# A decoder layer on eight cores: a float32 inverse and mixing, norm vectors spread by TensorE, separate buffers for the spectra, a new order on GpSimd, weights laid out by partition

**Trace summary.** The page is one execution under the profiler, slowest core; times in us unless marked ns, Lnnn a source line. Parts: engine busy times, 40 slices in busy tenths (PEclk is TensorE's granted clock), DMA queues, the critical chain, the costliest instruction groups (busy, mean ns, idle before and its releaser), DMA issues.

```text
span 206.8 us, 2905 instructions; the slowest of 8 cores (202.0 to 206.8 us)
## 1 busy us (share of the span) xinstructions
PE 187.1 (90%) x1062; PEld 157.6 (76%) x1062; DVE 152.5 (74%) x292; ACT 117.6 (57%) x192; POOL 81.2 (39%) x62
## 2 busy tenths in 40 slices
PE   6878979979899998999999999899999999999950
PEld 4655867878688896978799989767788877878940
DVE  2077998899868999997883762479898784576664
ACT  3285557954985103524768994665977739912320
POOL 2004668996948469401110000622786710012221
PEclk9999999999999999999999999999999999999996
DMA  5999999700037969999000000000000000001111
GB/s 139 224 319 171 265 351 315 263 33 2 0 101 158 149 146 206 226 193 349 5 3 0 2 0 3 0 0 0 0 6 0 0 0 0 3 0 51 51 46 57
DMA packets 12558, 19.84 MB, mean 96 GB/s; under 512 B 2688, under 2 KB 4928, under 8 KB 12544
## 3 DMA queue, kind: packets, MB, share of 16 engines
q1 hardware_dynamic: 12304, 19.53, 36.3%
q10 hardware_dynamic: 144, 0.10, 0.2%
q0 software_dynamic: 96, 0.03, 0.1%
HBM read 18.58 MB, written 1.05 MB: 95 GB/s over the span
## 4 chain that ended last, share of the span: by engine, by line
PE 54%; DVE 19%; DMA 10%; SPq 6%; ACT 5%; issue 5%; POOLq 0%; POOL 0%; DVEq 0%; ACTq 0%
PE bank L849 32%; PE bank L1015 11%; DMA wq_raw<-in_L_xattn_wq_dram 10%; PE bank L839 7%; PE bank L978 3%; DVE ctx_hl L1247 2%; DVE pr L1386 1%; SPq L360 1%; DVE fx L1247 1%; DVE tix L1371 1%; SPq L354 1%; ACT wq L530 1%; DVE hot L1389 1%; DVE hot L1378 1%; DVE mix L1392 1%
## 5 line engine op out<-in xcount | busy, mean ns | idle before, releaser
L440 POOL TENSOR_TENSOR dec_lo<-dec_raw,dec_hi 128x2048 fp32r<-128x2048 f32 x2 | 9.2, 4606 | 31.1 <-DVE act L1247 23.4
L1015 PE MATMUL bank<-gT,enc_hi 128*128 128x256 f32 (+1 forms) x104 | 18.7, 310 | 0.3 <-ACT gT L530 0.3
L431 POOL TENSOR_TENSOR rstd<-var,mhalf 128x1 f32<-128x1 f32 x8 | 4.4, 550 | 33.3 <-DVE var L1575 33.3
L1015 PEld LDWEIGHTS bank<-gT,enc_hi 128*128 128x128 f32 x104 | 14.9, 191 | 1.4 <-DVE x L1409 0.6
L1247 DVE TENSOR_TENSOR act<-sig,act 128x512 fp32r<-128x512 f32 (+1 forms) x11 | 7.1, 642 | 11.5 <-ACT sig L737 11.4
L849 PE MATMUL bank<-k,e1b 128*128 128x512 f32 (+1 forms) x36 | 13.4, 380 | 0.5 <-DVE k L1502 0.5
L839 PE MATMUL bank<-wk,fx 128*128 128x512 f32 x48 | 11.7, 395 | 2.0 <-POOL wk L440 1.1
L1539 DVE SCALAR_TENSOR_TENSOR eh<-bank,eh 128x512 fp32r<-128x512 f32 x16 | 10.7, 685 | 3.5 <-ACT eh L765 3.4
L849 PE MATMUL bank<-k,e1a 128*128 128x512 f32 (+1 forms) x36 | 12.9, 367 | 0.0
L1539 DVE SCALAR_TENSOR_TENSOR act<-bank,act 128x512 fp32r<-128x512 f32 x16 | 10.9, 689 | 2.4 <-ACT act L765 2.3
L427 POOL TENSOR_TENSOR rstd<-var,mhalf 128x2 f32<-128x2 f32 x6 | 4.6, 763 | 19.5 <-DVE var L1282 19.4
(11 more groups left out here) (240 smaller groups left out, 551.2 us busy)
## 6 DMA issues: line engine op xcount, KB each, us to landing
enc_raw<-in_L_ffn_enc_w_dram SPq DMA_DIRECT2D x2, 1024.0 KB, 14.8
e1a_raw<-in_L_ffn_e_w_dram SPq DMA_DIRECT2D x2, 1024.0 KB, 12.0
dec_raw<-in_L_ffn_dec_w_dram SPq DMA_DIRECT2D x2, 1024.0 KB, 15.3
cin<-in_ctx_dram SPq DMA_DIRECT2D x2, 512.0 KB, 14.4
wk_raw<-in_L_xattn_wk_dram SPq DMA_DIRECT2D x1, 1024.0 KB, 13.5
wv_raw<-in_L_xattn_wv_dram SPq DMA_DIRECT2D x1, 1024.0 KB, 18.9
wq_raw<-in_L_xattn_wq_dram SPq DMA_DIRECT2D x1, 1024.0 KB, 19.7
wo_raw<-in_L_xattn_wo_dram SPq DMA_DIRECT2D x1, 1024.0 KB, 16.5
```

What stands on the lines that cost most here:

```text
L431: nc.gpsimd.tensor_tensor(rstd2[:, k, i:i + 1], var2[:, k, i:i + 1], mhalf[:, 0:1], ALU.pow).then_inc(s["rstd2"], 1)
L440: nc.gpsimd.tensor_tensor(lo, raw, hi, ALU.subtract).then_inc(s["pool_lo"], 1)
L1015: mm = nc.tensor.matmul(enc_bank(k, tokens)[:, tokens], enc[i][:, c, here], gT[:, j, c, tokens], start=(i, j, c) == (0, 0, 0), stop=j == 1 ...
```

**Old kernel.**

| what | value |
| --- | --- |
| runs | 207.38, 209.18, 226.12 us |
| the profiled execution, its own time | 208.57 us |
| its span on the slowest core (core 3) | 206.8 us |
| spans of the 8 cores | 202.0 to 206.8 us |
| granted TensorE clock, mean of each core | 0.974 to 0.993 |
| TensorE products busy | 187.1 us, 90% of the span |
| TensorE weight loads busy | 157.6 us, 76% |
| VectorE busy | 152.5 us, 74% |
| ScalarE busy | 117.6 us, 57% |
| GpSimd busy | 81.2 us, 39% |
| HBM read, written | 18.58 MB, 1.05 MB |
| chain that ended last, by engine | PE 54%, DVE 19%, DMA 10%, SPq 6%, ACT 5%, issue 5% |

**Reference program.**

```python
# 1. state space layer
xp = x @ Wp + bp
lam = sigmoid(log_neg_lambdas)
h[t] = lam * h[t - 1] + xp[t] * B_param            # a scan along the tokens
z = (h @ C_param per head) @ Wo + bo + x
x1 = layernorm(x + layernorm(z) * ln_gamma + ln_beta)

# 2. autocorrelation attention, 16 heads of 32 features
Q, K, V = x1 @ wq, ctx @ wk, ctx @ wv              # heads x features x tokens
corr = irfft(rfft(Q) * conj(rfft(K)))              # along the tokens
top_vals, top_idx = top_k(corr, 5)
w = softmax(top_vals)
out = sum_i w[i] * V[(t - top_idx[i]) % 32]        # rolls the 32 features of a head
x2 = layernorm(x1 + out @ wo)

# 3. feed forward with a mixture of 8 experts of which 2 count
cont = sigmoid(x2 @ enc_w + enc_b) @ s2c_w + s2c_b
moe = sum of two experts of relu(cont @ e_w1 + e_b1) @ e_w2 + e_b2
dec = sigmoid(sigmoid(moe @ c2s_w + c2s_b) @ dec_w + dec_b)
result = layernorm(x2 + layernorm(dec) * ln_g + ln_b)
```

**Patch.**

- The inverse transform and the mixing of the values take plain float32 operands (`prod`, `idft`, `vT`, `bd`): one product each where there were three, and no parts are made of them. `bd` has one buffer per sequence.
- The norm's gamma and beta arrive as one row and TensorE spreads them over the partitions by a product with ones; ScalarE copies them out. GpSimd clears the row buffers ahead of the loads.
- The spectra of keys and of queries have a buffer each (`fxk`, `fxq`) in place of one (`fx`); the scan's input is written to PSUM, one place per sequence.
- GpSimd, ScalarE and VectorE have new orders of their lists.
- The second sequence's context also comes already transposed from HBM, so its transposes on TensorE are left out.
- The first keys are computed for both halves side by side, the first queries with their passes in another order. The warming products ahead of the first projection are 5 in place of 12.
- Eight weights are laid out in HBM by partition, so each partition reads one run.

```diff
-WARM = (5, 12)
+WARM = (5, 5)
...
+def turned(ctx):
+    return ctx.reshape(B_ALL, S, C, P).transpose(0, 3, 2, 1)
+def by_partition(w):
+    return w.reshape(-1, P, w.shape[-1]).transpose(1, 0, 2)
...
-        w2, bo_raw, u, h, hs, xb = at("w2", 6144, 2, D, dt=F32R), at("bo_raw", 44032, D), at("u", 7168, S), at("h", 7424, S), at("hs", 7680, 2, S, dt=F32R), at("xb", 8192, 2, TT, D)
+        w2, bo_raw, ln_row, h, hs, xb = at("w2", 6144, 2, D, dt=F32R), at("bo_raw", 44032, D), at("ln_row", 44544, 2 * D), at("h", 7424, S), at("hs", 7680, 2, S, dt=F32R), at("xb", 8192, 2, TT, D)
-        fx = at("fx", 22528, 2, C, 2 * P, dt=F32R)
+        fxk, fxq = at("fxk", 22528, 2, C, 2 * P, dt=F32R), at("fxq", 31744, 2, C, 2 * P, dt=F32R)
-        prod, spec = at("prod", 29696, 4, D), at("spec", 31744, 2, 2, D, dt=F32R)
+        prod = at("prod", 29696, 4, D)
-        dft, idft = at("dft", 33792, 2, TT, S, dt=F32R), at("idft", 34816, 2, 2 * S, dt=F32R)
+        dft, idft = at("dft", 33792, 2, TT, S, dt=F32R), at("idft", 34816, 2 * S)
-        vT = at("vT", 44032, 2, C, S, dt=F32R)
+        vT = at("vT", 44032, C, S)
-        cin1, bds, ms = at("cin1", 46080, TT, D), at("bds", 46080, 2, C, P, dt=F32R), at("ms", 46080, 2, G, dt=F32R)
+        cin1, bd0, bd1, ms = at("cin1", 46080, TT, D), at("bd0", 46080, C, HB, DH), at("bd1", 46080 + D, C, HB, DH), at("ms", 46080, 2, G, dt=F32R)
+        cT_raw = at("cT_raw", 16384 + C * S, C, S)
...
-        s2cd, e2d = dram3(t["L0_ffn_s2c_w"]), t["L0_ffn_e_w2"].rearrange("e (q p) d -> p (e q) d", p=P)
-        encd, decd = dram3(t["L0_ffn_enc_w"]), dram3(t["L0_ffn_dec_w"])
+        s2cd, e2d = t["L0_ffn_s2c_w"], t["L0_ffn_e_w2"].rearrange("e (q p) d -> p (e q) d", p=P)
+        encd, decd = t["L0_ffn_enc_w"], t["L0_ffn_dec_w"]
         e1d = t["L0_ffn_e_w1"].rearrange("e d h -> d e h")
         experts = lambda ap: ap.rearrange("p (e h) -> p e h", e=NE)
...
                 sp.dma_start(xin[0][:, 1], xv[0][:, 1]).then_inc(s["x_in0_last"], 16)
-                sp.dma_start(wp_raw, dram3(t["L0_attn_Wp"])).then_inc(s["wp_in"], 16)
+                sp.dma_start(wp_raw, t["L0_attn_Wp"]).then_inc(s["wp_in"], 16)
+                sp.wait_ge(s["row_cleared"], 2)
+                sp.dma_start(ln_row[0:1, :], t["attn_ln"].partition_broadcast(1)).then_inc(s["ln_in"], 16)
+                for i, row in enumerate((0, 32)):
+                    sp.dma_start(bo_raw[row:row + 1, :], t["bo_rows"][i:i + 1]).then_inc(s["bo_in"], 16)
                 sp.dma_start(c_diag, t["c_diag"]).then_inc(s["cdiag_in"], 16)
                 sp.dma_start(w2_raw, t["L0_attn_Wo"]).then_inc(s["w2_in"], 16)
                 sp.dma_start(cin[0], cv[0]).then_inc(s["c_in0"], 16)
-                sp.dma_start(bo_raw[lower, :], t["bo_rows"]).then_inc(s["bo_in"], 16)
-                sp.dma_start(beta, t["attn_ln"][D:].partition_broadcast(P)).then_inc(s["beta_in"], 16)
                 sp.dma_start(flat(dft_raw), t["dft"]).then_inc(s["dft_in"], 16)
                 sp.dma_start(xin[1], xv[1]).then_inc(s["x_in1"], 16)
-                sp.dma_start(wk_raw, dram3(t["L0_xattn_wk"])).then_inc(s["wk_in"], 16)
-                sp.dma_start(gamma, t["attn_ln"][0:D].partition_broadcast(P)).then_inc(s["gamma_in"], 16)
-                sp.dma_start(wv_raw, dram3(t["L0_xattn_wv"])).then_inc(s["wv_in"], 16)
+                sp.dma_start(wk_raw, t["L0_xattn_wk"]).then_inc(s["wk_in"], 16)
+                sp.dma_start(wv_raw, t["L0_xattn_wv"]).then_inc(s["wv_in"], 16)
                 sp.dma_start(cin[1], cv[1]).then_inc(s["c_in1"], 16)
-                sp.dma_start(wq_raw, dram3(t["L0_xattn_wq"])).then_inc(s["wq_in"], 16)
-                sp.dma_start(idft_raw, t["idft"]).then_inc(s["idft_in"], 16)
-                sp.dma_start(wo_raw, dram3(t["L0_xattn_wo"])).then_inc(s["wo_in"], 16)
+                sp.dma_start(wq_raw, t["L0_xattn_wq"]).then_inc(s["wq_in"], 16)
+                sp.dma_start(idft, t["idft"]).then_inc(s["idft_in"], 16)
+                sp.dma_start(wo_raw, t["L0_xattn_wo"]).then_inc(s["wo_in"], 16)
                 sp.dma_start(mats_raw, t["mats"]).then_inc(s["ffn_small_in"], 16)
                 sp.dma_start(rows_raw, t["bias_rows"]).then_inc(s["ffn_small_in"], 16)
...
                     sp.dma_start(enc_raw[:, 2 * i:2 * i + 2], encd[:, 2 * i:2 * i + 2]).then_inc(s[f"enc{i}_in"], 16)
+                sp.wait_ge(s["v_made"], 2)
+                sp.dma_start(cT_raw, t["ctx_t"][1]).then_inc(s["cT_in"], 16)
                 sp.wait_ge(s["x1"], B * TT)
                 sp.dma_start(ln, t["ffn_ln"].partition_broadcast(P)).then_inc(s["ffn_ln_in"], 16)
...
             def _(pool):
+                nc.gpsimd.memset(ln_row, 0.0).then_inc(s["row_cleared"], 1)
+                nc.gpsimd.memset(bo_raw[lower, :], 0.0).then_inc(s["row_cleared"], 1)
...
-                pool.wait_ge(s["beta_in"], 16)
+                pool.wait_ge(s["ln_kept"], 1)
                 pool.wait_ge(s["x_in0_last"], 16)
+                shifted(0)
                 pool.wait_ge(s["ctx_lo"], 1)
-                shifted(0)
+                shifted(1)
                 weight("wk0")
                 weight("wk1")
                 root(0)
...
                 weight("wv0")
                 root(1)
                 weight("wv1")
-                shifted(1)
                 root(3)
+                pool.wait_ge(s["ctx_lo"], 2)
                 weight("wq0")
                 weight("wq1")
-                weight("idft")
+                root(4)
                 prepared()
-                root(4)
+                real_part(0)
+                pool.wait_ge(s["x1_lo"], TT * B)
                 weight("wo")
-                real_part(0)
-                pool.wait_ge(s["sp_lo"], 2)
-                pool.wait_ge(s["x1_lo"], TT * B)
                 weight("enc0")
-                pool.wait_ge(s["cT_lo"], 3)
-                weight("enc1")
                 real_part(1)
                 pool.wait_ge(s["x1"], B * TT)
-                pool.wait_ge(s["pool_lo"], pool_at("enc1"))
                 pool.wait_ge(s["sp_re"], 2)
                 for i, (ap, value) in enumerate(((k2[upper, :].bitcast(F32), 0.0), (k2[64:65, :].bitcast(F32), 1.0), (k2[96:97, :].bitcast(F32), 1.0),
...
+                pool.wait_ge(s["bd_full"], 1)
+                weight("enc1")
+                root(2)
+                root(5)
...
                 pool.wait_ge(s["sp_re"], 2)
                 nc.gpsimd.memset(e1b[upper, :].bitcast(F32), 0.0).then_inc(s["late_cleared"], 1)
                 pool.wait_ge(s["late_cleared"], 6)
                 for i, row in enumerate((MOE, MOE + 32)):
                     pool.dma_start(e1b[row:row + 1, :].rearrange("o (p n) -> o p n", n=P), b1[:, i, :]).then_inc(s["bias_in"], 16)
-                root(2)
-                root(5)
...
+                    for i in range(2):
+                        act.wait_ge(s["dk_made"], 2 * b + i + 1)
+                        rounded(pair(fxk, 0, i), bank[DK[b][i]][:, :], s["fxk_hi"])
+                def query_spectra(b):
+                    if b:
                         act.wait_ge(s["fq_made"], 2 * b)
                     for i in range(2):
-                        act.wait_ge(s["dk_made"], 2 * b + i + 1)
-                        rounded(pair(fx, 0, i), bank[DK[b][i]][:, :], s["fxk_hi"])
-                def query_spectra(b):
-                    act.wait_ge(s["fk_made"], 2 * b + 2)
-                    for i in range(2):
                         act.wait_ge(s["dq_made"], 2 * b + i + 1)
-                        rounded(pair(fx, 0, i), bank[DQ[b][i]][:, :], s["fxq_hi"])
+                        rounded(pair(fxq, 0, i), bank[DQ[b][i]][:, :], s["fxq_hi"])
...
-                    act.wait_ge(s["sp_im"], b + 1)
-                    if b:
-                        act.wait_ge(s["corr_made"], 2 * b)
-                    else:
-                        act.wait_ge(s["prep_lo"], PREP_LO)
-                        act.wait_ge(s["b1_lo"], 1)
-                    rounded(spec[:, 0, 1], prod[:, 1, :], s["sp_hi"])
-                    act.wait_ge(s["sp_re"], b + 1)
-                    rounded(spec[:, 0, 0], prod[:, 0, :], s["sp_hi"])
                 def values(b, i):
                     if b:
...
-                def blocks(b):
-                    act.wait_ge(s["bd_full"], b + 1)
-                    if b:
-                        act.wait_ge(s["o_made"], 2 * b)
-                    else:
-                        act.wait_ge(s["cT_made"], 4)
-                        act.wait_ge(s["ctx_lo"], 2)
-                    rounded(w4(bds, 0), bd.rearrange("p c h d -> p (c h d)"), s["bd_hi"])
...
                 x_rounded(0)
-                nc.scalar.activation(loaded[:, 1:2], loaded[:, 2:3], ACT.Exp)
-                act.wait_ge(s["bo_in"], 16)
+                for i, (row, bk) in enumerate(((beta, 6), (gamma, 1))):
+                    act.wait_ge(s["ln_made"], i + 1)
+                    rounded(row, bank[bk][:, :], s["ln_kept"])
```

(130 more changed lines are left out.)

59 lines of the change are left out of this document (33 added, 26 removed).

**After the run.** Change in run time: -4.1%.

The changed kernel takes 199.44 us (median of 10 runs, 198.86 to 201.15) beside 208.68 us for the kernel before (10 runs at the same time). The ratio is 0.9593, with a 95% interval of 0.9551 to 0.9635: 8.5 us less by the ratio and 9.2 by the medians, where the prediction had 4.3. Runs more than 1.5% above the fastest of the same kernel, nearly all of them with some cores at a lower TensorE clock than the others, count in the medians given here but not in the ratios.

What follows compares the result with a forecast made beforehand. Up to about 115 us TensorE was taken to bound the kernel, everything queuing on its products. Work 2.9 + waits 2 + 1 - new waits 1.6 = 4.3 us less, from 208.3 to 204.0 us, range 199.5 to 208.0.

Steps and rivals of the forecast that it cites:

- Inverse, plus 0.4 us each: Inverse transform of each sequence on TensorE: 8 float32 products, 3.4 us for 3.0 us; twice, that adds 0.8 us.
- Mixing, 1.1 us less each: Mixing of the values on TensorE: falls from 2.8 to 1.7 us, twice, so 2.2 us go.
- Transposes, 1.0 us less: TensorE's eight transposes of the second context: they go, 1.0 us less.
- Spreading for warming, 0.5 us less: TensorE's start: seven of twelve warming products go (2.2 us), two spreading products come in (1.7 us).
- Own work in sum, 2.9 us less: TensorE's own work: inverse, mixing, transposes, warming and spreading products together, net 2.9 us less.
- Waits: TensorE's waits up to about 115 us: 2 us less from earlier loads, perhaps 1 us from less splitting.
- the two largest: TensorE's 2.4 us wait for the second input and 1.3 us for the normed tokens: shrink by about 2 us together.
- all others: Short waits: VectorE and ScalarE lose the splitting of spectra, values and blocks, worth perhaps 1 us.
- New waits, 1.6 us: Load queue standing until GpSimd clears two row buffers, scan's own buffers, real part on GpSimd, norm rows: 1.6 us lost.
- The cause of the 1.3 us wait: Wait for the normed tokens: hangs on the query weights' landing, because ScalarE rounds them ahead of the first norm.
- The strongest way to no gain: Clearing holds every later load for 3 us, first projection waits for the norm row; ends near 208 us.

**Why the prediction was right in direction and half too small.**

The prediction said: TensorE's own work falls by 2.9 us, its waits by about 3 us, 1.6 us of new waits come in; 204.0 us, range 199.5 to 208.0. Measured were 199.44 us, beside 208.68 us before: at the lower end of the range (0.06 us below it by the median), and twice the gain.

**The main cause: TensorE stands idle less, most of all in the attention stage.** On the slowest core its idle time fell by 6.4 us (19.7 to 13.3) and its busy time by 2.5 us (187.1 to 184.6). Its listed waits in the first 115 us fell from 10.4 to 3.9 us; about 4.5 us of that lie in the attention stage (20 to 100 us) and about 2 us ahead of it. The gain comes from several places, and none of them alone carries half of it:

- **The plain float32 inverse and mixing** are the largest single part: alone on the kernel before they gave 205.27 us, 3.3 us less. In the trace 3.05 us of it lie behind the second values. 1.9 us of that is mixing work. The other 1.2 us is the time from the second values to the mixing, which fell as the spectrum is no longer split into parts that TensorE waits for.
- **The small loads of the norm vectors and bias rows**: with the two broadcasts and the block put back into the changed kernel, with twelve warming products and without the spreading, it took 202.36 us, about 3.0 us more. In the kernel before, the second input was used at 16.5 us after a wait of 2.4 us; after the change at 15.2 us with no wait (the slowest core of each). The larger part of the 3.0 us goes with a lower clock of TensorE on single cores: the one execution in which no core was granted less than 0.984 took 200.05 us, the other three had a core at 0.967 to 0.975 and took 202.3 to 204.2 us.
- **The second context, transposed in HBM, and the separate spectra buffers with ScalarE's new order**: between the first queries and the second keys the changed kernel gained 1.9 us. 1.0 us are the eight transposes. The other 0.9 us is a wait for the second keys' spectra, whose rounding on ScalarE stood behind an encoder weight that waited 3.05 us. No run undid either of the two, so their sizes are read from the timelines alone.
- **GpSimd's new order**: without its wait ahead of the query weights the changed kernel took 200.15 us, 0.7 us more, and all eight cores lost 0.7 us in the stretch between the first values and the first queries.
- **The wait for the key weights' rest, 1.1 us**, is gone as well. It is gone too in each of the three kernels that undo one part of the change, so neither the small loads nor the layout is needed for it by itself. The new order of the first keys and of GpSimd's list remain as causes; no run undid them.

These shares overlap and were not measured on one base, so they are not to be added up exactly. Where a wait goes, the next one may show in its place: alone on the kernel before the same GpSimd wait gave about 1 us, and the layout of the weights about 2.3 us, but with the old layout put back the changed kernel took 199.39 us, the same within the noise.

Point by point:

- **Inverse, plus 0.4 us each: right for the first.** From start to start 3.27 us in place of 2.87 us. The second had taken 3.8 us besides 0.8 us of waits, cut in two by them, and takes 3.45 us now, so it got shorter.
- **Mixing, 1.1 us less each: nearly right.** 0.8 and 1.06 us less. I had taken 0.21 us for a float32 product of 128 columns; 8 of them took 1.83 us, 0.23 us each. And I had taken the listed 2.8 us for the mixing before, which is 2.63 us from start to start.
- **Transposes, 1.0 us less: right.**
- **Spreading for warming, 0.5 us less: wrong, it cost 1.0 us on the slowest core.** All twelve warming products had taken 3.68 us, the last seven of them 1.75 us and not 2.2. After the change the five took 2.27 us (6.96 to 9.23 us) and the two spreading products 2.45 us (9.23 to 11.68 us) and not 1.7, so the first projection starts 1.0 us later. The price of 0.43 us for each of the four records of the spreading is right on core 3 of the changed kernel (starts at 7.15, 7.58, 8.00 and 8.43 us); on the slowest core two of the records took 0.86 us each (starts at 9.23, 10.09 and 10.94 us). So the price held, but the work fell into a stretch in which the records still came at half the pace. On the mean of the eight cores the stretch from the first warming product to the second product of the first projection took 4.1 us in place of 3.9.
- **Own work in sum, 2.9 us less: too much.** By the items above it fell by about 1.8 us on the slowest core.
- **Waits: the step that failed.** I gave 2 us to the two largest and 1 us to all others, and did not go through the list. The two largest lost 3.7 us and the others 2.8, together 6.5 us. Each break also costs more than its listed idle time: the 24 transform products with the 1.3 us wait in them took 3.13 us besides it, where uncut they take 2.88, and the 24 products of the first keys 5.85 us besides their wait in place of 5.56. Six breaks fewer at 0.25 us are worth about 1.5 us more (an estimate from these two).
- **New waits, 1.6 us: wrong.** Clearing the two rows took GpSimd 0.95 and 0.52 us, while three loads were being issued. The next load's issue started at 2.17 us, where the kernel before issued its next one at 2.10 us, so the queue was held for less than 0.1 us. I had priced the clearing from a GpSimd subtraction that reads two operands. The one new wait in TensorE's list is 0.3 us ahead of the first output of the scan.
- **The two errors partly cancel.** Own work was put 1.1 us too high, and the waits, net of new ones, at 1.4 us in place of 6.5. That the forecast still reached half the gain is partly luck.
- **The cause of the 1.3 us wait: half right.** The prediction hung it on the landing of the query weights, as ScalarE rounds them ahead of the first norm. ScalarE did wait 1.3 us for them, and with the weights' layout alone on the kernel before, which lets their load be issued at 9.35 in place of 13.02 us, TensorE's wait was gone on all eight cores. But there is a second cause, for which the prediction had no term. VectorE's rest of the normed tokens took 2.73 us in the kernel before and 0.69 us after, and the rest of the context 3.41 and 1.22 us, because GpSimd was at work on the query weights beside them. With GpSimd alone held back until the context rest was made, the wait was also gone on all eight cores, though ScalarE still waited up to 2.2 us for the weights on some of them. Either cure was enough.
- **The strongest way to no gain, a load queue held for 3 us by the clearing: did not happen**, as above.

The Trainium skill, page "SBUF — State Buffer", section "Who interferes with whom", says that a VectorE instruction with two inputs in SBUF contends with a GpSimd instruction that reads SBUF. The traces agree, in the slowing and in the exception: the context rest, 1.22 us on its own, took 3.42 us in the changed kernel as soon as GpSimd was let at the query weights, while VectorE's rests with one input in PSUM kept their 0.69 us beside GpSimd.

The Trainium skill, page "FP8 and Floating Point Precision", section "TensorE Precision Notes", gives a true float32 product four passes through the array. The trace does not show passes; it shows eight products as 16 records, and their time comes near the four at 256 columns only. 8 products of 256 columns took 3.27 us, 0.41 us each, while 24 float32r products of 256 columns took 2.87 us, 0.12 us each, a ratio of 3.4 to 1. At 128 columns 8 products took 1.83 us, 0.23 us each, and 24 float32r products 2.63 us, 0.11 us each, 2.1 to 1. That is why one float32 product in place of three float32r products made the first inverse longer (0.41 us for 0.36) and the mixing shorter (0.23 us for 0.33): the float32r product hardly got cheaper with half the columns.

**What to carry to other kernels.**

Price the waits one by one from the list before pricing the work: in a kernel whose busiest engine is at 90%, the small waits together can be worth more than any change of arithmetic: 6.5 us of waits against 1.8 us of work here. Where three passes over split operands can become one float32 pass, count what goes on the other engines and in the handoffs as well: TensorE's first inverse got slower by 0.4 us, and the stretch around the second still got shorter. Undo a part both alone on the old kernel and in the new one, since the same layout was worth 2.3 us in the first and nothing that could be measured in the second. And read a stage on every core: one core's wait can have two causes of which either is enough, and only the cores and kernels in which one of them is missing show it.

**What the runs showed of the hardware.**

- **A wait early in the kernel can cost twice.** The mean granted clock between 12 and 24 us was 0.72 on six cores in the profiles of the kernel before (core 4), of the layout alone (2, 3 and 7) and of the added GpSimd wait alone (0 and 5). TensorE had waited 1.9 to 3.2 us for the second input on each of them, and its products were longer a microsecond or two later. On seven more cores the mean was 0.86 to 0.88, on three of these after a wait for the first projection's weights (0.7 to 2.2 us) and at most 1.5 us for the second input. It is not certain to happen: core 3 of the kernel before kept 1.00 after 2.37 us, core 5 with the layout alone after 2.4 us, and cores 1, 2 and 7 of the changed kernel with the broadcasts back after 2.0 to 2.1 us. In the changed kernel, with at most 1.3 us of waiting at this place, all eight cores kept 1.00.
- **The clock of single cores sets part of the time.** In nine executions of the kernel before, 37 of 72 cores had a mean clock of 0.982 or lower over the whole span, and they took 205.0 us on the mean where the others took 203.9. With the changed kernel it was 1 of 96 cores; with the larger loads put back into it 5 of 24, at 200.0 us beside 197.6.
- **Products of one shape do not cost the same at the start.** In one row of twelve warming products of the kernel before, the third started 0.42 us before the fourth (8.00 and 8.42 us), and from the fifth on they came 0.23 us apart (8.70, 8.93, 9.16 us), on core 3. On core 6 the step from 0.43 to 0.23 us came only at 10.8 us, on core 4 they came 0.23 us apart from 6.3 us on. The clock column shows 1.00 on both sides of it, so what the step is stays open.
- **A tiny VectorE instruction can be caught as well.** In the kernel before, an instruction on a 128x2 variance took 1.79 us in place of the 0.17 us that it takes elsewhere, beside GpSimd's sum of the second input (35.71 to 38.12 us):

```profile
36.35 1.79 DVE L1282 TENSOR_SCALAR var<-mv 128x2 f32<-128x2 f32 x1
38.05 0.68 DVE L1247 TENSOR_TENSOR x_hl<-x,x_hl 128x512 fp32r<-128x512 f32 x1
39.48 2.73 DVE L1247 TENSOR_TENSOR x_hl<-x,x_hl 128x512 fp32r<-128x512 f32 x1 [0.74 <-ACT x L618]
42.13 3.41 DVE L1247 TENSOR_TENSOR ctx_hl<-cin,ctx_hl 128x1024 fp32r<-128x1024 f32 x1
```
